# A two-layer cross-attention and expert kernel: the ramp of layer 0 with batch 0's keys stored to DRAM and read back

### What does this kernel compute?

```python
def _L0_xattn_ref(q, k, v, w_out, b_out):      # H = 16, D = 8
    qh, kh, vh = (split(q), split(k), split(v))
    scores = jnp.einsum('bhqd,bhkd->bhqk', qh, kh) * scale
    weights = jax.nn.softmax(scores, axis=-1)
    out = jnp.einsum('bhqk,bhkd->bhqd', weights, vh)
    out = out.transpose(0, 2, 1, 3).reshape(B, S, E)
    return out @ w_out.T + b_out
...
x = x + _L0_xattn_ref(_layernorm(x), ctx_1024, ctx_1024, L0_xattn_w_out, L0_xattn_b_out)
x = x + _L0_ffn_ref(_layernorm(x), L0_ffn_Wr, L0_ffn_W1, L0_ffn_W2)
x = x + _L1_xattn_ref(_layernorm(x), ctx_1024, ctx_1024, L1_xattn_W_Q, ...)
x = x + _L1_ffn_ref(_layernorm(x), L1_ffn_w_gate, L1_ffn_w_up, L1_ffn_w_down)
```

### What does the change do?

The ramp of layer 0 gets its own order on TensorE and ScalarE (`ramp_pe`, `ramp_act`). Batch 0's keys are stored to `kd` and read back like the others', with three stores for each piece of tokens (one for each part, written to all its slots by a broadcast source) in place of six; the slots' order is permuted so that a part's slots are evenly spaced. The pieces of batches 4 to 7 are split on GpSimd (`keys0_parts_pool`). The context's permuted copies go to `ctx_t`, the `neg` constant to `hg`, and GpSimd zeroes the second slots in the prologue. Batch 0's `mt` goes out on ScalarE's DMA queue right after its copy, in both layers. The loads of `ctxt` and `x` are cut into other pieces. In layer 1 the key stores go out one slot per expert tile, by the loop that the kernel before has too.

```diff
-Q_SLOT = (0, 0, 0, 1, 1, 2)
-K_SLOT = (0, 1, 2, 0, 1, 0)
+Q_SLOT = (0, 0, 0, 2, 1, 1)
+K_SLOT = (2, 1, 0, 0, 0, 1)
+K_SLOTS = ((2, 5, 1), (1, 6, 4), (0, 1, 1))
...
+        def store_keys(eng, L, c, tokens, done):
+
+            first, last, step = K_SLOTS[c]
+            n = tokens.stop - tokens.start
+            rows = kd[L].rearrange("(s q) p t -> (q p) s t", s=SLOTS)[:, first:last:step, tokens]
+            eng.dma_start(rows, kp[:, c, tokens].unsqueeze(1).to_broadcast([P, rows.shape[1], n])).then_inc(done, 16)
...
+        def keys0_whole_act(act, j):
+
+            cols, n = piece_tokens(j)
+            act.wait_ge(sm("p_k", 0), j + 1)
+            C.copy(kp[:, 0, cols], piece_bank[j][:, 0:n]).then_inc(sm("k_whole"), 1)
+            C.copy(kr[:, cols], piece_bank[j][:, 0:n]).then_inc(sm("k_whole"), 1)
+
+        def keys0_parts_pool(pool, j):
+            cols, n = piece_tokens(j)
+            pool.wait_ge(sm("k_whole"), 2 * (j - 3) + 2)
+            link(pool, G.tensor_tensor(kr[:, cols], kr[:, cols], kp[:, 0, cols], ALU.subtract), "pool_chain")
+            link(pool, G.tensor_copy(kp[:, 1, cols], kr[:, cols]), "pool_chain")
+            G.tensor_tensor(kp[:, 2, cols], kr[:, cols], kp[:, 1, cols], ALU.subtract).then_inc(sm("k_split"), 1)
+
+        def turn_query(pe, n):
+            pe.wait_ge(sm("xn_ready"), n + 1)
+            if n:
+                pe.wait_ge(sm("parts_ready"), n)
+            for t in range(TPB):
+                last = T.matmul(misc[:, P * t:P * t + P], xn[:, 2 * n + t, :], ident[:, :],
+                                start=(t == 0), stop=(t == 1), skip_group_check=True)
+            last.then_inc(sm("t_done"), 1)
+
+        def ramp_pe(pe):
             pe.wait_ge(sm("ident"), 1)
             keys0_turn_pe(pe, 0)
             pe.wait_ge(sm("ident"), 2)
             keys0_less_pe(pe, 0, 0)
             keys0_less_pe(pe, 0, 1)
+            turn_query(pe, 0)
+            query_less_pe(pe, 0, 0, 0)
+            query_less_pe(pe, 0, 0, 1)
+            keys0_turn_pe(pe, 1)
+            turn_query(pe, 1)
+            for c in range(2):
+                keys0_less_pe(pe, 1, c)
+                query_less_pe(pe, 0, 1, c)
+
+        def ramp_act(act):
+            for c in range(3):
+                keys0_part_act(act, 0, c)
+            cperm_act(act, range(2, 6))
+            act.wait_ge(sm("t_done"), 1)
+            for c in range(3):
+                query_part_act(act, 0, 0, c)
+            act.wait_ge(sm("qzero"), 1)
+            act.wait_ge(sm("parts_ready"), 1)
+            for i in ACT_SLOTS:
+                query_slot(act, 0, i)
+            for c in range(3):
+                keys0_part_act(act, 1, c)
+                act.wait_ge(sm("t_done"), 2)
+                query_part_act(act, 0, 1, c)
+            cperm_act(act, range(6, 8))
...
         def prologue_sp(sp):
-            for i, (a, z) in enumerate(((0, 2), (2, 4), (4, 16))):
+            for i, (a, z) in enumerate(((0, 2), (2, 4), (4, 8))):
                 sp.dma_start(ctxt[:, a:z, :], c_v[:, a:z, :]).then_inc(sm("ld_ctx", i), 16)
+            keys_sp(sp, 0, 0)
+            sp.wait_ge(sm("q_evac"), 2)
+            sp.wait_ge(sm("qzero"), 1)
+            query_slot(sp, 0, 0)
+            sp.wait_ge(sm("kd_piece", 0), 16 * 3)
             sp.wait_ge(sm("kzero"), 1)
-            for c in range(3):
-                sp.wait_ge(sm("k_part"), c + 1)
-                direct_keys(sp, 0, c)
-                if c == 0:
-                    direct_keys(sp, 1, c)
...
+            load_keys_sp(sp, 0, 0)
+            query_slot(sp, 0, 1)
+            query_slot(sp, 0, 2)
+            sp.dma_start(ctxt[:, 8:16, :], c_v[:, 8:16, :]).then_inc(sm("ld_ctx", 3), 16)
+            sp.dma_start(x[:, 6:16, :], x_v[:, 6:16, :]).then_inc(sm("ld_x", 3), 16)
+            keys_sp(sp, 0, 1)
+            sp.wait_ge(sm("q_evac"), 4)
+            sp.wait_ge(sm("qzero"), 2)
+            for i in range(3):
+                query_slot(sp, 1, i)
+            sp.wait_ge(sm("kd_piece", 1), 16 * 3)
+            sp.wait_ge(sm("kzero"), 2)
+            load_keys_sp(sp, 0, 1)
+            sp.wait_ge(sm("parts_ready"), 2)
+            for i in range(3, SLOTS):
+                query_slot(sp, 1, i)
...
-            act.dma_start(x[:, 4:16, :], x_v[:, 4:16, :]).then_inc(sm("ld_x", 2), 16)
-            for c in range(3):
-                keys0_part_act(act, 0, c)
-            act.wait_ge(sm("kzero"), 1)
-            for c in (1, 2):
-                act.wait_ge(sm("k_part"), c + 1)
-                direct_keys(act, 1, c)
-            cperm_act(act, range(2, 4))
+            act.dma_start(x[:, 4:6, :], x_v[:, 4:6, :]).then_inc(sm("ld_x", 2), 16)
+            ramp_act(act)
...
-        ACT_SLOTS = (2, 5)
-        FIRST_SLOTS = ACT_SLOTS
+        ACT_SLOTS = (5, 4, 3)
+        FIRST_SLOTS = (2, 3)
...
                 if L == 0 and (b, s) == (-3, 2):
-                    second_keys_sp(sp)
-                if L == 0 and (b, s) == (-3, 2):
+                    neg_sp(sp, 0)
                     weights_sp(sp, 0, 2)
-                if L == 0 and (b, s) == (-2, 2):
-                    neg_sp(sp, 0)
-                if L == 0 and (b, s) == (-1, 2):
+                    keys_sp(sp, 0, 2)
+                if L == 0 and (b, s) == (0, 2):
                     neg_sp(sp, 1)
+                if L == 0 and s == 3 and b in (0, 1):
+                    keys_sp(sp, 0, 3 + b)
...
-                if L == 0 and (b, s) == (-2, 2):
-                    keys_sp(sp, 0)
...
-                if s == 6 and ok(b + 1):
+                if s == 6 and ok(b + 1) and b >= 0:
                     n = b + 1
                     sp.wait_ge(*upto("mt_evac", L, n + 1))
                     sp.dma_start(qstack[MROW:P, n % RING, :, :], mt[:, n % 2, :]).then_inc(sm("m_loaded", n % 2), 16)
...
+                if L == 0 and s == 1 and b in (0, 1):
+                    keys0_parts_pool(pool, 3 + b)
...
                     C.copy(mt[:, n % 2, :], misc[0:48, 0:S]).then_inc(sm("mt_evac"), 1)
+                    if n == 0:
+                        act.wait_ge(*upto("mt_evac", L, 1))
+                        act.dma_start(qstack[MROW:P, 0, :, :], mt[:, 0, :]).then_inc(sm("m_loaded", 0), 16)
...
-                            pe.wait_ge(sm("k_first"), 16 * 2 * SLOTS)
+                            pe.wait_ge(sm("k_loaded0", 0), 32)
```

More of the change, by code:

```diff
@@ L1 @@
+import struct
 from contextlib import ExitStack
@@ L46 @@
 NB = FC * B * S // 512
+NEG_PAIR = struct.unpack("<f", bytes((0x80, 0xBF, 0x80, 0xBF)))[0]
 def emit(nc, A, out):
@@ L162, in emit @@
         ex_flat = ex[:, :, :, :, :].rearrange("p a b c d -> p (a b c d)")
-        neg = ex_flat[0:3 * RING, 0:PAIRS * S // 2].bitcast(BF16)
+        neg_f = hg[0:3 * RING, :, :].rearrange("p a b -> p (a b)")
+        neg = neg_f.bitcast(BF16)
         kst_f = kstack[:, :, :, :, :].rearrange("p a b c d -> p (a b c d)").bitcast(F32)
@@ L194, in col @@
             return sc[:, i:i + 1]
[L196 to L201, removed]
         def flat(ap):
@@ L222, in keys0_turn_pe @@
             for t in range(a, z):
-                last = T.matmul(piece_bank[j][:, P * (t - a):P * (t - a) + P], xn[:, t, :], ident[:, :],
-                                start=(t == a), stop=(t == z - 1), skip_group_check=True)
+                bank = piece_bank[j][:, P * (t - a):P * (t - a) + P]
+                if j < 3:
+                    last = T.matmul(bank, ctx_t[:, P * t:P * t + P], ident[:, :], start=(t == a), stop=(t == z - 1), skip_group_check=True)
+                else:
+                    last = T.transpose(bank, ctx_t[:, P * t:P * t + P], ident[:, :])
             last.then_inc(sm("p_k", 0), 1)
@@ L269, in keys1_act @@
             act.wait_ge(sm("ld_w"), 16 * 9)
-            act.wait_ge(sm("kd_stored", 0), 16 * SLOTS)
+            for j in range(5):
+                act.wait_ge(sm("kd_piece", j), 16 * 3)
             for c in range(4):
@@ L274, in keys1_act, with keys_sp @@
                     C.activation(dst, ps[c][:, :], ACT.Identity, bias=bqk[:, 1:2]).then_inc(sm("a_k", 1), 1)
[L276 to L283, removed]
+        def keys_sp(sp, L, j):
             if L == 1:
@@ L287, in keys_slot_sp, with load_keys_sp @@
                 sp.wait_ge(sm("d_k", 1), 4)
-            sp.dma_start(kd[L][SROW * i:SROW * i + SROW, :, tokens].rearrange("q p t -> (q p) t"), kp[:, K_SLOT[i], tokens]).then_inc(sm(done, L), 16)
+                sp.dma_start(kd[1][SROW * j:SROW * j + SROW, :, :].rearrange("q p t -> (q p) t"), kp[:, K_SLOT[j], :]).then_inc(sm("kd_stored", 1), 16)
+                return
+            for c in range(3):
+                if j < 3:
+                    sp.wait_ge(sm("k_part"), 3 * j + c + 1)
+                else:
+                    sp.wait_ge(sm("k_whole"), 2 * (j - 3) + 2)
+                    sp.wait_ge(sm("k_split"), j - 2)
+                store_keys(sp, 0, c, piece_tokens(j)[0], sm("kd_piece", j))
+        def load_keys_sp(sp, L, n):
+            for r in range(2):
```

(119 more changed lines are left out.)

7 lines of the change are left out of this document (1 added, 6 removed).

### Where does the old version spend its time?

One profiled execution on the slowest core, in us unless ns is written; L12 is line 12 of the kernel. 1 busy time (PEld: TensorE's weight loads), 2 busy tenths in 40 slices (PEclk: granted clock), 3 DMA queues, 4 the chain that ended last, 5 costly groups with the idle time before them and its releaser, 6 DMA issues.

```text
span 469.6 us, 9587 instructions
## 1 busy us (share of the span) xinstructions
PE 371.2 (79%) x3069; PEld 244.6 (52%) x3069; DVE 362.5 (77%) x1191; ACT 270.9 (58%) x547; POOL 157.0 (33%) x339
## 2 busy tenths in 40 slices
PE   2775999899999447999904889999999884982537
PEld 1443666566655345989902346666666451431236
DVE  7786999899974755575446999999989556899882
ACT  3362777676778127234502257777777855598941
POOL 2562333556443378400055244454532110000000
PEclk9996999999999869999965689999999995996759
DMA  7364543333401012146123212221220000000002
GB/s 199 94 214 131 144 117 105 114 82 99 119 22 57 13 57 63 52 153 224 53 78 89 68 48 76 60 65 38 68 71 4 3 1 1 1 0 0 0 1 89
DMA packets 53381, 33.75 MB, mean 72 GB/s; under 512 B 4924, under 2 KB 50236, under 8 KB 53332
## 3 DMA queue, kind: packets, MB, share of 16 engines
q1 hardware_dynamic: 48844, 29.38, 21.1%
q0 software_dynamic: 1024, 2.10, 1.4%
q10 hardware_dynamic: 3464, 1.67, 1.3%
HBM read 15.86 MB, written 10.09 MB: 55 GB/s over the span
## 4 chain that ended last, share of the span: by engine, by line
PE 55%; DVE 15%; issue 9%; ACT 8%; DMA 6%; POOL 2%; ACTq 2%; SPq 1%; DVEq 0%; POOLq 0%
PE ps L980 11%; PE ps L947 10%; PE ps L967 9%; PE ps L1254 5%; PE ps L1245 4%; DMA qstack<-mt 4%; DVE mx L866 3%; PE ps L1478 3%; PE ps L1494 3%; DVE am L1384 2%; PE ps L1019 2%; PE ps L1005 1%; DVE kstack L1402 1%; DVE stat L796 1%; PE ps L1011 1%
## 5 line engine op out<-in xcount | busy, mean ns | idle before, releaser
L866 DVE TENSOR_REDUCE mx<-ps 128x2 f32<-128x512 f32 x256 | 172.7, 682 | 20.1 <-PE ps L967 19.8
L705 ACT ACTIVATE ex<-ps 128x512 f32<-128x512 f32 x256 | 137.8, 603 | 28.8 <-PE ps L947 27.2
L967 PE MATMUL ps<-kstack,qstack 122*128 122x256 bf16 x512 | 89.2, 291 | 8.6 <-DVE mx L866 4.8
L947 PE MATMUL ps<-qstack,kstack 128*128 128x256 bf16 x512 | 80.7, 279 | 10.2 <-DMA qstack<-mt 7.2
L980 PE MATMUL ps<-ex,vpad 128*32 128x256 f32 x1024 | 68.5, 385 | 0.1
L967 PEld LDWEIGHTS ps<-kstack,qstack 122*128 122x128 bf16 x512 | 46.8, 102 | 31.8 <-DVE mx L866 17.9
L947 PEld LDWEIGHTS ps<-qstack,kstack 128*128 128x128 bf16 x512 | 46.3, 100 | 29.3 <-ACT ex L705 11.3
L980 PEld LDWEIGHTS ps<-ex,vpad 128*32 128x32 f32 x1024 | 26.7, 109 | 24.8 <-issue 10.9
L605 POOL DMA_INDIRECT ctxt<-ys_d,gslot x16 | 15.7, 980 | 48.5 <-DMA ys_d<-on 44.7
L1467 PE MATMUL ps<-c,w3t 128*128 128x512 f32 x48 | 23.6, 652 | 10.3 <-ACT w L1359 10.3
L612 POOL TENSOR_SCALAR xn<-x,nw,nmr 128x128 f32<-128x128 f32 x28 | 12.4, 451 | 42.9 <-DVE nmr L819 42.6
(11 more groups left out here) (209 smaller groups left out, 654.8 us busy)
## 6 DMA issues: line engine op xcount, KB each, us to landing
qstack<-qparts SPq DMA_DIRECT2D x92, 64.0 KB, 2.3
kstack<-kd SPq DMA_DIRECT2D x30, 192.0 KB, 3.1
w<-in_L_ffn_W SPq DMA_DIRECT2D x16, 256.0 KB
kd<-c SPq DMA_DIRECT2D x6, 512.0 KB, 2.8
kd<-c SPq DMA_DIRECT2D x6, 384.0 KB, 3.7
ot<-xs_d SPq DMA_DIRECT2D x23, 64.0 KB, 1.8
ys_d<-on SPq DMA_DIRECT2D x23, 64.0 KB, 1.7
out<-x SPq DMA_DIRECT2D x4, 256.0 KB, 2.2
```

Of the source, the lines that this page charges most:

```text
L705: C.activation(ex[:, n % 4, r, :, :], st_bank[u % 3][:, :].rearrange("p (k q) -> p k q", k=2), ACT.Exp, scale=ISQ).then_inc(sm("exp_done"), 1)
L866: V.reduce_max(mx[:, n % 2, :, r, p], a_bank[u % 3][:, :].rearrange("q (t k) -> q t k", t=2), AX.X).then_inc(sm("red_done"), 1)
L947: last = T.matmul(st_bank[u % 3][:, S * t:S * t + S], kstack[:, b % RING, r, s, P * t:P * t + P], qstack[:, b % RING, s, :], start=(t == 0 ...
L967: last = T.matmul(a_bank[u % 3][:, S * t:S * t + S], qstack[0:MROW, n % RING, p, P * t:P * t + P], kstack[0:MROW, n % RING, r, p, :], star ...
```

### How fast was the old version?

| what | value |
|---|---|
| time, median of 3 runs | 473.08 us (472.28 to 474.65) |
| profiled execution, own time | 472.66 us |
| its span | 469.6 us |
| TensorE (PE) busy | 371.2 us, 79% |
| VectorE (DVE) busy | 362.5 us, 77% |
| ScalarE (ACT) busy | 270.9 us, 58% |
| GpSimd (POOL) busy | 157.0 us, 33% |
| mean granted TensorE clock | 0.906 |

### What was expected?

The prediction took layer 0's steady loop as keeping TensorE full, so only an earlier step (0, 0) counts; 4 + 2.9 + 0.5, about 7.5 us, gave 465.5 us, range 460.5 to 470.5.

### What happened to the run time?

The edit saved 1.3% of the run time.

| what | before | after |
|---|---|---|
| median | 472.68 us (472.10 to 474.65, 4 runs) | 466.29 us (464.65 to 468.43, 4 runs) |
| profiled execution, own time | 472.66 us | 465.93 us |
| its span | 469.6 us | 463.8 us |
| mean granted TensorE clock | 0.906 | 0.897 |

The ratio is 0.9871 with a 95% interval of 0.9834 to 0.9907: 6.4 us less, where 465.5 us was forecast. In a later set of runs the same kernel took 468.08 us against 472.12, ratio 0.9921 (0.9898 to 0.9945).

What follows compares the result with a forecast made beforehand.

Steps and rivals of the forecast that it cites:

- earlier first maximum pass: Start of layer 0's ramp: first scores at 16.5 us, ScalarE no longer issuing key DMAs in between; 4 us won.
- earlier hand-over to step (0, 0): End of layer 0's ramp: batch 0's maxima, sent by ScalarE at once, land near 40 us; another 2.9 us.
- half a microsecond of lighter work: Layer 0's ramp: fewer interleaved key matmuls may save half a microsecond.
- nothing counted elsewhere: GpSimd's splits, needed only for batch 4 on, and layer 1: nothing counted for either.
- The way to slower: SyncE's queue: ctxt and x loads ahead of batch 1's stores delay step (0, 0) by 2 us, 475 us; slower 0.06.

### Why the time fell, and by less than the ramp gained

The prediction had 465.5 us as the sum of an earlier first maximum pass (4 us), an earlier hand-over to step (0, 0) (2.9 us) and half a microsecond of lighter work, with nothing counted elsewhere. Measured were 466.29 against 472.68 us, and in a later set of runs 468.08 against 472.12.

**The main cause is an earlier step (0, 0), the first step of the second pass: 34.87 us instead of 42.97.** The prediction had named that step as all that counts, and 7.5 of these 8.10 us.

**The start.** The first maximum pass was put at 16.5 us and came at 16.33, against 20.45. The reason given, that ScalarE no longer issues key DMAs ahead of the queries, is shown: with batch 0's keys sent from SBUF again ScalarE issued its slots of the queries at 13.95 us instead of 11.37, the pass waited for them and started at 21.09, step (0, 0) at 39.00, and the kernel took 471.02 us, ratio 0.9991 with an interval that holds 1. The trip through DRAM did not hold the pass: the keys' loads were issued by 11.67 us, the queries' last slots by 13.37.

But the reason is not the whole of it, and that the sum came out is partly luck. It ran over the queries' slots. Those of the kernel before were issued by 14.89 us, and with the 2.6 us of landing that the prediction took they are there near 17.5 (an estimate), 3 us ahead of its first pass. There TensorE came to the pass at 20.45 without idle time, straight from transposing the keys of batches 2 and 3:

```profile
18.74 1.91 PE L223 MATMUL ps<-ident,xn 128*128 128x128 f32 x8
```

The change puts that transposing behind the start of the pass, at 17.66. With the new order of TensorE and ScalarE but batch 0's keys from SBUF, TensorE stood ready at 17.99, 2.46 us earlier than before. The prediction had no term for this order, and no run takes it back alone, so its share of the 4.1 us is not shown.

**The hand-over: here a step failed.** "Sent by ScalarE at once, they land near 40: another 2.9 us" was too small and gave the wrong reason. From the start of the maxima's copy to step (0, 0) it took 6.48 us before and 2.98 after, so 3.5 were won. With the maxima given back to SyncE it was 2.94 us in one trace and 4.29 in another, and the time the same as the change's, run side by side (467.94 against 468.08 us). In the kernel before, SyncE came to the maxima, copied by 36.86, only at 40.38, behind six key stores, two loads that wait for such stores and two DMAs of the `neg` constant:

```profile
30.11 4.30 SPq L288 DMA_DIRECT2D kd<-c  x6
...
37.41 1.28 SPq L506 DMA_DIRECT2D kstack<-kd  x2
...
38.79 1.54 SPq L333 DMA_DIRECT2D kstack<-ex  x2
```

In the change three stores are left there, from 27.10 to 28.74, and the loads behind them are issued by 33.18. So this shorter list of SyncE's alone frees the maxima. In the kernel before, which keeps its stores, ScalarE's queue does help: that move, with the constant placed elsewhere, brought step (0, 0) to 38.40 and the time to 468.61 us. Either remedy is enough, to within 1.3 us; the change has both. The term came out small because VectorE's last maximum at 40.13 was taken as a bound. It belongs to batch 1, and the second pass waits only for batch 0's.

The half microsecond for fewer interleaved key matmuls came out in size: from the first pass to the maxima's copy 16.04 us before, 15.56 after. Its reason is not shown. In the kernel before with those maxima by ScalarE, which has all the key matmuls but no longer sets the constant in VectorE's ramp, the same interval was 14.99.

The Trainium skill (DMA: Bandwidth & Descriptors, Issuing engines are not separate DMA queues) says that issuing DMAs from several engines only saves the sequencer's time. For the ramp the traces agree: from the start of the maxima's copy to step (0, 0) 2.98 us by ScalarE, 2.94 by SyncE when nothing lay in front.

**Nothing for the later stages: this failed too.** The prediction counted nothing for GpSimd's splits of later keys nor for layer 1, and so kept the ramp's gain to the end. In the traces the lead grew to 9.88 us at the end of layer 0's attention, 2.4 more than the 7.5 forecast, and 4.08 of it were lost behind. That 466.29 lies so near 465.5 is therefore partly luck: two misses cancel. These leads over the kernel before, in us, are from the traces, one execution each (the last column: medians of the runs):

| kernel | step (0, 0) | end of layer 0's attention | end of layer 1's | span | median |
|---|---|---|---|---|---|
| the change | 8.10 | 9.88 | 6.20 | 5.8 | 6.4 |
| the change, later runs | 7.94 | 9.69 | 4.62 | 4.0 | 4.0 |
| the change, but batch 0's maxima by SyncE | 7.85 | 8.88 | 8.21 | 8.6 | 4.5 |
| the same, later runs | 6.77 | 7.33 | 4.37 | 3.8 | 4.2 |
| kernel before, but those maxima by ScalarE | 4.57 | 6.40 | 4.27 | 4.9 | 3.7 |
| the change, but batch 0's keys from SBUF | 3.97 | 5.67 | 1.69 | 1.9 | 1.3 |
| the change, but the second key slot zeroed earlier | 7.28 | 8.27 | 1.92 | 1.1 | 3.1 |

All gain some more in layer 0's loop (why was not traced), and all lose from its end to the end of layer 1's attention, 0.7 to 6.4 us. Nor does the time follow the lead one for one: the kernel before with its maxima on ScalarE's queue has ratio 0.9935 (0.9899 to 0.9971), and the change with its maxima by SyncE, run beside it, 0.9924 (0.9890 to 0.9958), though step (0, 0) begins 3.3 us apart in their traces. Three parts of the loss can be named; in the change's first trace 1.2 us lie outside them.

One is TensorE's clock between layer 0's attention and the first expert tile, where TensorE is busy half the time. The same stretch in the kernel with the maxima by SyncE and in the change in its later run (columns: stretch, its length in us, busy us and instructions of PE, PEld, DVE, ACT and POOL, granted clock, DMA share, GB/s):

```profile
146.09:174.52 28.43, 14.60 (x70) 10.04 (x71) 18.38 (x87) 10.96 (x24) 18.45 (x34) 0.76 0.14 45
```

```profile
145.28:175.72 30.44, 17.74 (x71) 11.67 (x72) 17.75 (x87) 11.19 (x24) 18.62 (x35) 0.61 0.13 44
```

At a granted clock of 0.76 it takes 28.43 us (28.57 in the kernel before), at 0.71 29.17 and 29.40, at 0.67 29.81, at 0.61 30.39, 30.44 and, in the kernel that zeroes the second key slot first, 30.56; 1.0 is the 2.4 GHz level and 0.5 the 1.2 GHz level. The same instructions keep PE busy for 14.60 us or 17.74. The kernel before's trace is at the good end. The order by clock fits every trace; why the clock falls longer in some was not tested.

The second belongs to the change. In layer 1 the maxima on ScalarE's queue take longer. The timeline of the kernel before there, then of the kernel after:

```profile
270.49 0.37 ACT L772 CAST mt<-ps 48x256 bf16<-48x256 f32 x1 [1.05 <-PE ps L1030]
...
270.88 0.87 SPq L531 DMA_DIRECT2D qstack<-mt  x1
...
273.37 1.03 PE L947 MATMUL ps<-qstack,kstack 128*128 128x256 bf16 x4 [0.86 <-DMA qstack<-mt]
```

```profile
263.26 0.36 ACT L820 CAST mt<-ps 48x256 bf16<-48x256 f32 x1 [1.17 <-PE ps L1077]
...
263.66 1.29 ACTq L823 DMA_DIRECT2D qstack<-mt  x1
...
266.88 0.96 PE L994 MATMUL ps<-qstack,kstack 128*128 128x256 bf16 x4 [1.71 <-DMA qstack<-mt]
```

From the copy's start to the first matmul behind it: 2.88 us before, 3.62 after. In all five traces with ScalarE's queue it is 3.62 to 3.68, in all three with SyncE's 2.88 to 2.98. By the rule of the Trainium skill named above (DMA: Bandwidth & Descriptors, Issuing engines are not separate DMA queues) the queue would make no such difference; the measurement decides. So 0.7 us are lost in layer 1 by the part that saves between nothing and 1.3 in layer 0.

The loss is larger behind it. From that copy to the end of layer 1's attention it is 111.33, 111.90 and 112.07 us with SyncE's queue, and 113.09 to 114.73 with ScalarE's, some 2 us on the average, and the granted clock behind the hand-over is 0.99 to 1.00 with SyncE's, 0.97 to 0.98 with ScalarE's. Why the clock goes with the queue was not tested.

The third is among the expert tiles, 50.77 us for 49.50, at full clock in both. Its cause stays open: the key stores have another order of parts there, but the change's later run took 50.03, and the kernel with batch 0's keys from SBUF, which has that order too, 49.87.

**The way to slower** that was named, batch 1's keys held behind the loads of ctxt and x, did not come: their loads are issued at 21.15, and the first steps of batch 1's first pass ran ahead of step (0, 0) at 34.87.

### What carries over to other kernels?

When one engine issues all transfers in order, look for the transfer that the main loop waits for and read what that queue issues in front of it; shortening the list and using a second queue are two remedies for one wait, so their gains don't add. Bound a hand-over by what the next step reads, not by when an engine ends. A lead won in a ramp has to be followed through the later stretches, since 10 us at the end of the first loop were 4 to 6 at the end of the kernel.

### What did the runs show of the hardware?

- GpSimd's first arithmetic stood back for no wait that the profile shows: it began at 11.25 after its last zeroing had ended at 4.46 (6.79 us), and 7.21 us after it in the kernel that zeroes the second key slot first. What is queued behind it there runs late.
- A zeroing of 128x2048 f32 by GpSimd stretched a VectorE operation on two columns from 0.17 us to 1.83, and two normalisations of 128x128 from 0.68 to 1.75.
- The DMA of the maxima took ScalarE 1.29 to 1.33 us to issue in the kernel after, SyncE 0.79 to 0.87 in the kernel before and with the maxima given back to it; in the kernel before with that one move ScalarE too needed only 0.83 in layer 0, and from the copy to the first matmul that made no difference there (2.95 us against 2.98).
- Twelve runs of the change spread from 464.74 to 471.48 us, and the shorter ones had mostly the higher mean clock (0.904 at 464.74, 0.887 at 471.48): a ramp's gain of 4 us needs many runs to be seen.
